# Queries of three attentions: four stacked projections and an on-chip mask, or one projection stacked through DRAM

## The chip, the cores and the metric

The kernel runs on one core of one Trainium2 chip. The metric is the device time of one execution in microseconds (us).

## The reference, cut to what matters

The input is 32 sequences of 64 tokens with 128 features, and a context of the same shape. Two decoder layers follow each other. Among their blocks are three multi-head attentions with 16 heads of 8 features. Each one needs its queries from a 128x128 projection:

```python
# attention 0 (layer 0, self): q, k = split(x @ W_attn.T); causal scores
# attention 1 (layer 0, cross): q = x1 @ Wq.T + bq;  k, v from ctx
# attention 2 (layer 1, cross): q = x4 @ w_q + b_q;  k, v from ctx
scores = einsum('bhqd,bhkd->bhqk', q, k) * 8 ** -0.5
att = softmax(scores)
y = einsum('bhqk,bhkd->bhqd', att, v)
```

The other blocks (a ternary convolution feed-forward, two single-head attentions, eight dense experts at the end of layer 1, six layer norms) are untouched.

## The kernel before

**Chunks and blocks.** The 2048 tokens are four chunks of 512 tokens. `build` runs `chunk_block` four times, once for chunk 0 and three times in a loop. `experts_block` then follows for the last chunk. The expert feed-forward of chunk c is cut into steps and interleaved with the attention work of chunk c+1: the table `PLACES` (line 78) says how many steps run at each named place, in the program order of every engine. At "queries0" there are three steps, at "queries1" and "queries2" one each, in a multi-head attention one per iteration. In chunk 0 there are no experts yet. Instead ACT and POOL split the expert weights w1e (2 MB, loaded by SP at line 636) and w2e (2 MB, line 656) into halves there.

**Streams.** In a chunk all attention work is done for two streams s0 and s1 of 256 tokens each, alternately. Every engine runs its instructions in the order in which they are written. They wait for each other only by semaphores. The order of each engine is written out by hand.

**Numbers as halves.** fp32 values enter f16 matmuls as a high half (f16 of the value) and a low half (the rest). For the scores, queries and keys are "stacked": 32 partitions carry one head's 8 features, four combinations of halves each. `qs` has 128 partitions x 4 groups g x 512 tokens.

**Queries.** `project_queries` (line 702) multiplies the same 256 tokens with four 128x128 fp32 weight blocks of `wq`, whose columns repeat each feature four times, and puts the four results into quarters of two PSUM banks (`stacked_bank`, line 592). `mask_queries` (line 1015, ACT) computes for each of the four the f16 value where a per-partition mask is 1 and zero elsewhere. `stack_queries` (line 1195, DVE) subtracts this from the PSUM value and writes `qs`. So a partition gets either the high half or the low half. `scores` on PE waits for all four of `stack_q` (line 775). Per attention and stream these are four fp32 projections, four ACT and four DVE instructions. There are twelve such places: three attentions in each of four chunks.

**Keys.** Keys are projected once. ACT writes the high half (line 992 or 994), DVE the low half (line 1186 or 1188) into `kh` or `kh1`, and `stack_keys` (line 640) on the SP queue moves them: two DMAs write them twice into a DRAM scratch (line 645), SP waits until both have landed, and four DMAs of 64 KB read them back into `ks` in the stacked order (line 649). SP does this for stream 0 and then stream 1 of key 0, of key 1 and of key 2, in that order. Keys 0 and 1 are projected at the start of the chunk, key 2 after attention 0. The SP queue ends with the loads of the next chunk (line 1881) and the store of the last one.

**Multi-head attention.** Iteration i of `multi_head` computes the scores of a quarter of the stream (PE), the row maximum (DVE, line 1219), the shift (DVE, line 1227), the exponential (ACT, line 1042), the transposition (PE, line 750), its halves (ACT line 1035, DVE line 1235) and the product with the values (PE, lines 766 and 767). In iteration 0, PE waits for the queries of s0 and of s1 in this order. DVE does both row maxima ahead of both shifts.

**Prologue.** ACT's DMA queue loads the constants, rows, columns, `wp` (17 blocks of 128 columns), `wq` (12 blocks), `wg` and `b2`. DVE waits for the small ones of these at line 483.

Of the kernel before, what the change touches and what calls it, by code (L numbers as in the profile page):

```python
# [23 lines left out]
F16 = mybir.dt.float16  # L24
# [34 lines left out]
WEIGHTS = ["k0", "k1", "v1", "o1", "rq", "rk", "rqs", "rks", "rv", "ro",  # L59
           "k2", "v2", "o2", "fq", "fk", "fv", "fo"]  # L60
ATTENTIONS = 3

COLS = ["k1", "v1", "k2", "v2", "fq", "fk"]
QCOL, B1COL = len(COLS), len(COLS) + 2 * G

# [4 lines left out]
          "cos": (448, 64), "sin": (512, 64), "is_lo": (576, 1)}  # L70
NCONST = 577
# [69 lines left out]
def allocate(nc, ctx):  # L141
# [17 lines left out]
    k.wq = sb("wq", [P, ATTENTIONS * G * P])  # L159
# [8 lines left out]
    k.qcol_lo = sb("qcol_lo", [P, 2 * G])  # L168
# [12 lines left out]
    k.qs = sb("qs", [P, G, CT], F16)  # L181
    k.ks0 = sb("ks0", [P, G, 4, CT], F16)
# [107 lines left out]
    k.q_masked = sems("q_masked")  # L290
# [54 lines left out]
    assert k.last_sem.num - k.first_sem.num == 137  # L345
# [5 lines left out]
def shared_buffers(nc, k):  # L351
# [13 lines left out]
    k.q_lo = [k.pt[:, s, 0].rearrange("p l (g t) -> p (l g) t", t=ST) for s in STREAMS]  # L365
    k.xdup = [k.sx[:, s, 0, :].rearrange("p (b d) -> p b d", d=D) for s in STREAMS]
    k.ssx, k.sp = ([t[:, s, 0, 0:ST].rearrange("p (t m) -> p t m", m=P) for s in STREAMS] for t in (k.sx, k.pr))
    k.k_scratch = [[nc.dram_tensor(f"k_scratch{n}{s}", (4 * P, ST), F16, kind="Internal").ap() for s in STREAMS]
                   for n in range(3)]
# [24 lines left out]
def prologue(nc, k, ins):  # L394

    with ExitStack() as ctx:
# [9 lines left out]
        with nc.Block() as block:  # L406
# [12 lines left out]
            def _(act):  # L419
# [4 lines left out]
                act.dma_start(k.wq[:], ins["wq"]).then_inc(k.w_in, 16)  # L424
# [7 lines left out]
                act.wait_ge(k.w_in, 16 * 3)  # L432
# [32 lines left out]
            def _(dve):  # L465
# [20 lines left out]
                step(V.tensor_scalar(k.qcol_lo[:], k.cols[:, QCOL:QCOL + 2 * G], k.const("is_lo"), None, ALU.mult))  # L486
# [74 lines left out]
def chunk_block(nc, k, ins, chunk, out=None, before=None):  # L561
# [30 lines left out]
    def stacked_bank(s, g):  # L592

        return (bank_s(s), bank_t(s))[g // 2][:, g % 2 * ST:g % 2 * ST + ST]

# [35 lines left out]
    with nc.Block() as block:  # L631

        @block.sync
        def _(sp):
# [4 lines left out]

            def stack_keys(n, s, hl, stacked):  # L640
# [5 lines left out]
                sp.wait_ge(k.spread_k[s], 32 * (n + 1))  # L646
# [21 lines left out]
        def _(pe):  # L668
# [1345 lines left out]
```

## Time and profile before

| | |
|---|---|
| median of 3 runs | 846.78 us (845.61 to 855.09) |
| profiled execution | 845.3 us, span 843.2 us |
| PE busy (matmul) | 608.5 us, 72% of the span |
| DVE busy | 580.2 us, 69% |
| ACT busy | 442.0 us, 52% |
| POOL busy | 274.1 us, 33% |
| mean granted TensorE clock | 0.87 |
| DMA | 29.33 MB, mean 35 GB/s |

Busy shares are means over stages with different limits. "Idle before, releaser" in a row is the time that the engine stood still ahead of it, and what ended the wait. x2 means two instructions merged into one row. The granted clock is a share of 2.4 GHz.

### The profile page before, as it was taken

The page shows a single profiled execution, that of the slowest core. Times are in us where ns is not written, and L with a number is a line of the kernel's source. Part 1 is how long each engine was busy: PE and PEld are TensorE (multiplying, and loading weights), DVE is VectorE, ACT ScalarE, POOL GpSimd, SP SyncE. Part 2 cuts the span into 40 slices and gives each one's busy share as a digit, 9 for nine tenths or more (in the row PEclk, how much of TensorE's full clock was granted, in tenths as well). Part 3 has the DMA queues.
Part 4 walks back from the last instruction along what each step waited for, and adds up shares of the span by engine and source line. Part 5 has one row for each costly group of instructions (what it writes and reads, how often), then busy time and mean ns, then how long its engine had stood idle before and what let it go on. Part 6 is the DMA issues. An engine that isn't in the chain of part 4 may idle for free. (4 is left out here: it accounts for less than half of the span.)

```text
span 843.2 us, 13210 instructions
## 1 busy us (share of the span) xinstructions
PE 608.5 (72%) x4634; PEld 362.6 (43%) x4634; DVE 580.2 (69%) x1458; ACT 442.0 (52%) x885; POOL 274.1 (33%) x265
## 2 busy tenths in 40 slices
PE   0564765666979789683979788774878788784994
PEld 0433524444545335453545335453545335453331
DVE  6777866583896755674887755774978655764895
ACT  1553622352776555561867656552958555552551
POOL 6422041101142424332142425332242424231474
PEclk9976766687898899997899999996989899887998
DMA  9424000002301000002310000003310000002000
GB/s 255 138 64 140 12 0 1 0 2 63 101 23 29 1 1 1 0 2 78 95 42 16 2 0 1 1 1 90 89 51 1 2 0 1 1 1 76 0 1 12
DMA packets 41987, 29.33 MB, mean 35 GB/s; under 512 B 3577, under 2 KB 40449, under 8 KB 41538
## 3 DMA queue, kind: packets, MB, share of 16 engines
q1 hardware_dynamic: 41042, 25.97, 10.7%
q10 hardware_dynamic: 880, 2.50, 0.9%
q8 instruction: 41, 0.67, 0.3%
q14 instruction: 24, 0.20, 0.1%
HBM read 21.11 MB, written 7.34 MB: 34 GB/s over the span
## 5 line engine op out<-in xcount | busy, mean ns | idle before, releaser
L1850 POOL TENSOR_TENSOR hh<-r,hh 128x512 f16<-128x512 f32 x104 | 120.9, 1164 | 307.6 <-ACT hh L1727 295.2
L1724 ACT ACTIVATE r<-pZ,cols 128x512 f32<-128x512 f32 x102 | 70.3, 689 | 52.0 <-PE pZ L1613 49.2
L1042 ACT ACTIVATE pr<-sx 128x512 f32<-128x512 f32 x96 | 57.1, 632 | 31.1 <-DVE sx L1227 31.1
L1219 DVE TENSOR_REDUCE mx<-pS 128x8 f32<-128x512 f32 x96 | 62.2, 685 | 8.2 <-PE pS L739 7.9
L717 PE MATMUL pG<-consts,x 128*128 128x128 f32 x80 | 22.4, 376 | 62.4 <-DVE x L1304 53.9
L750 PE MATMUL pT<-consts,pr 128*128 128x128 f32 x384 | 57.5, 290 | 11.8 <-DVE pt L1235 9.9
L1533 POOL TENSOR_TENSOR rstd<-ve,half 128x2 f32<-128x2 f32 x40 | 28.9, 723 | 113.2 <-DVE ve L1296 112.3
L1235 DVE TENSOR_TENSOR pt<-pT,pt 128x512 f16<-128x512 f32 x96 | 61.8, 682 | 0.1
L1227 DVE TENSOR_TENSOR sx<-pS,mx 128x512 f32<-128x512 f32 x96 | 61.4, 681 | 0.0
L1727 ACT CAST hh<-r 128x512 f16<-128x512 f32 x96 | 59.3, 618 | 3.1
L1035 ACT CAST pt<-pT 128x512 f16<-128x512 f32 x96 | 52.5, 585 | 10.5 <-PE pT L750 10.4
L750 PEld LDWEIGHTS pT<-consts,pr 128*128 128x128 f32 x384 | 43.1, 146 | 27.2 <-ACT pr L1042 17.8
L739 PE MATMUL pS<-ks,qs 128*64 128x256 f16 x384 | 39.1, 297 | 18.2 <-DVE qs L1205 13.7
L1611 PE MATMUL pY<-hh,w2e 128*128 128x512 f16 x112 | 45.4, 406 | 8.9 <-DVE ym L1794 8.4
L1857 POOL TENSOR_TENSOR acc<-acc,ym 128x512 f32<-128x512 f32 x32 | 43.2, 1351 | 25.6 <-DVE ym L1794 25.6
L1304 DVE TENSOR_SCALAR x<-z,mv,rstd 128x128 f32<-128x128 f32 x80 | 41.6, 560 | 11.9 <-POOL rstd L1533 11.7
L1002 ACT COPY xT<-pG 128x256 f32<-128x256 f32 x32 | 11.9, 372 | 66.2 <-PE pG L717 66.2
L1611 PE MATMUL pZ<-x6h,w1e 128*128 128x512 f16 x107 | 43.4, 405 | 4.1 <-ACT r L1724 2.9
L766 PE MATMUL pG<-vb,pt 128*64 128x36 f16 x768 | 43.2, 191 | 2.8 <-DVE pt L1235 2.4
L1612 PE MATMUL pY<-hh,w2e 128*128 128x512 f16 x112 | 45.0, 402 | 0.0
L1613 PE MATMUL pY<-hh,w2e 128*128 128x512 f16 x112 | 45.0, 402 | 0.0
L1205 DVE SCALAR_TENSOR_TENSOR qs<-pS,cols,pt 128x256 f16<-128x256 f32 x32 | 14.0, 479 | 44.6 <-ACT pt L1021 44.3
(229 smaller groups left out, 1525.5 us busy)
## 6 DMA issues: line engine op xcount, KB each, us to landing
k_scratch<-kh SPq DMA_DIRECT2D x48, 128.0 KB, 2.0
ks<-k_scratch SPq DMA_DIRECT2D x96, 64.0 KB, 2.0
sx<-in_x SPq DMA_DIRECT2D x20, 128.0 KB, 3.0
hh<-in_w1e SPq DMA_DIRECT2D x1, 2048.0 KB, 8.7
hh<-in_w2e SPq DMA_DIRECT2D x1, 2048.0 KB, 8.7
xT<-in_xT SPq DMA_DIRECT2D x10, 128.0 KB, 2.4
cT<-in_cT SPq DMA_DIRECT2D x10, 128.0 KB, 2.6
x<-in_x SPq DMA_DIRECT2D x5, 256.0 KB, 3.1
```

The lines of the kernel that those rows point to most:

```text
L750: last = nc.tensor.transpose(bank_t(s)[:, p * P:(p + 1) * P], k.pr[:, s, n % 2, p * P:(p + 1) * P], ident)
L1035: nc.scalar.copy(k.pt[:, s, n % 2, 0, :], bank_t(s)).then_inc(k.probs_hi[s], 1)
L1042: nc.scalar.activation(k.pr[:, s, n % 2, :], k.sx[:, s, n % 2, :], ACT.Exp, scale=scale_mha).then_inc(k.exps[s], 1)
L1219: V.tensor_reduce(k.mx[:, s, n % 2, :], bank_s(s).rearrange("p (h s) -> p h s", s=S), AX_X, ALU.max).then_inc(k.row_max[s], 1)
L1227: V.tensor_tensor(k.sx[:, s, n % 2, :].rearrange("p (h s) -> p h s", s=S), bank_s(s).rearrange("p (h s) -> p h s", s=S), k.mx[:, s, n % 2, ...
L1235: V.tensor_tensor(k.pt[:, s, n % 2, 1, :], bank_t(s), k.pt[:, s, n % 2, 0, :], ALU.subtract).then_inc(k.probs_lo[s], 1)
L1611: nc.tensor.matmul(o, a[0], b[0], start=start, stop=False)
L1612: nc.tensor.matmul(o, a[0], b[1], start=False, stop=False)
L1613: return nc.tensor.matmul(o, a[1], b[0], start=False, stop=stop)
L1724: nc.scalar.activation(bufs[b % len(bufs)], banks[n % len(banks)], ACT.Relu, bias=col).then_inc(k.up_read, 1)
L1727: nc.scalar.copy(k.hh[:, e % 2, j, 0, :], bufs[b % len(bufs)]).then_inc(k.h_hi, 1)
L1850: Q.tensor_tensor(k.hh[:, e % 2, j, 1, :], bufs[b % len(bufs)], k.hh[:, e % 2, j, 0, :], ALU.subtract).then_inc(k.h_lo, 1)
```

## The change

The queries are projected once per stream, as an fp32 matmul into the stream's first bank, with three more blocks in `wp` in place of the twelve of `wq`. ACT takes the high half and DVE the low half, once each, into a new buffer `qh`. SP then writes each half twice into a new DRAM scratch (four DMAs of 64 KB per stream) and, when they have landed, reads the stacked order back with one DMA of 256 KB per stream. PE waits for that DMA. The queries' stacking stands on the SP queue behind key 0 and ahead of key 1 for attention 0, and behind key 2 for attentions 1 and 2. The mask column, its bias columns and their instruction in the prologue are gone.

```diff
-WEIGHTS = ["k0", "k1", "v1", "o1", "rq", "rk", "rqs", "rks", "rv", "ro",
-           "k2", "v2", "o2", "fq", "fk", "fv", "fo"]
+WEIGHTS = ["q0", "k0", "q1", "k1", "v1", "o1", "rq", "rk", "rqs", "rks", "rv", "ro",
+           "q2", "k2", "v2", "o2", "fq", "fk", "fv", "fo"]
...
-    k.wq = sb("wq", [P, ATTENTIONS * G * P])
-    k.qcol_lo = sb("qcol_lo", [P, 2 * G])
+    k.qh = sb("qh", [P, 2, CT], F16)
...
-                act.dma_start(k.wq[:], ins["wq"]).then_inc(k.w_in, 16)
...
-                step(V.tensor_scalar(k.qcol_lo[:], k.cols[:, QCOL:QCOL + 2 * G], k.const("is_lo"), None, ALU.mult))
...
+            def stack_queries(m):
+
+                for s in STREAMS:
+                    sp.wait_ge(k.q_lo[s], m + 1)
+                    dst = k.q_scratch[m][s].rearrange("(d a b) t -> a b d t", a=2, b=2)
+                    for c in range(2):
+                        for twin in range(2):
+                            sp.dma_start(dst[c, twin], toks(k.qh[:, c], s)).then_inc(k.spread_k[s], 16)
+                    spreads[s] += 64
+                for s in STREAMS:
+                    sp.wait_ge(k.spread_k[s], spreads[s])
+                    src = k.q_scratch[m][s].rearrange("(g p) t -> p g t", g=G)
+                    sp.dma_start(toks(k.qs[:], s), src).then_inc(k.stack_q[s], 16)
...
             for n, hl, stacked in ((0, k.kh, k.stack_k0), (1, k.kh1, k.stack_k1), (2, k.kh, k.stack_k2)):
                 for s in STREAMS:
                     stack_keys(n, s, hl, stacked)
+                if n == 0:
+                    stack_queries(0)
                 if n == 1 and before is None:
                     sp.wait_ge(k.expert_w_lo, PIECES)
                     sp.dma_start(k.hh_f32, ins["w2e"]).then_inc(k.expert_w_in, 16)
+            for m in (1, 2):
+                stack_queries(m)
...
-            def project_queries(m, s):
-
-                for g in range(G):
-                    cols = slice((G * m + g) * P, (G * m + g + 1) * P)
-                    last = mm(stacked_bank(s, g), k.wq[:, cols], part(k.xT, s), True, True)
-                last.then_inc(k.bank_filled[s], 1)
...
-                            pe.wait_ge(k.stack_q[s], G * (m + 1))
+                            pe.wait_ge(k.stack_q[s], 16 * (m + 1))
...
-                project_queries(0, s)
+                project("q0", k.xT, bank_s(s)[:, 0:ST], s)
...
-            def mask_queries(m, s):
+            def queries_hi(m, s):
 
                 act.wait_ge(k.bank_filled[s], filled(f"q{m}"))
-                for g in range(G):
-                    c = G * (m - 1) + g
-                    bias = 0.0 if m == 0 else k.qcol_lo[:, c:c + 1]
-                    nc.scalar.activation(k.q_lo[s][:, g, :], stacked_bank(s, g), ACT.Identity, scale=k.const("is_lo"),
-                                         bias=bias).then_inc(k.q_masked[s], 1)
+                bank, dst = bank_s(s)[:, 0:ST], toks(k.qh[:, 0], s)
+                if m == 0:
+                    i = nc.scalar.copy(dst, bank)
+                else:
+                    i = nc.scalar.activation(dst, bank, ACT.Identity, bias=k.col(f"q{m}"))
+                i.then_inc(k.q_hi[s], 1)
...
-            def stack_queries(m, s):
-
-                for g in range(G):
...
+            def queries_lo(m, s):
+
+                dve.wait_ge(k.q_hi[s], m + 1)
+                bank, hi, dst = bank_s(s)[:, 0:ST], toks(k.qh[:, 0], s), toks(k.qh[:, 1], s)
+                if m == 0:
+                    i = V.tensor_tensor(dst, bank, hi, ALU.subtract)
+                else:
+                    i = V.scalar_tensor_tensor(dst, bank, k.col(f"q{m}"), hi, ALU.add, ALU.subtract)
+                i.then_inc(k.q_lo[s], 1)
```

## Rows read from the trace of the kernel before

**Rows 1.** The page's busy times: us, share of the span, instructions.

```profile
PE 608.5 (72%) x4634; PEld 362.6 (43%) x4634; DVE 580.2 (69%) x1458; ACT 442.0 (52%) x885; POOL 274.1 (33%) x265
```

**Rows 2.** Windows: stretch, length, PE, PEld, DVE, ACT, POOL busy, granted clock, DMA, GB/s.

```profile
338.00:352.00 14.00, 8.06 (x35) 5.45 (x33) 8.20 (x26) 6.12 (x13) 5.46 (x7) 0.88 0.00 1
352.00:366.00 14.00, 12.93 (x144) 7.78 (x145) 13.99 (x27) 11.79 (x23) 3.47 (x3) 1.00 0.00 1
```

**Rows 3.** Timeline, chunk 1, key 0: start, us, engine, line, operation, idle before.

```profile
209.82 1.20 PE L680 MATMUL pS<-xT,wp 128*128 128x256 f32 x2
...
211.91 0.89 SPq L645 DMA_DIRECT2D k_scratch<-kh  x2
...
214.29 1.75 SPq L649 DMA_DIRECT2D ks<-k_scratch  x4
```

**Rows 4.** Timeline, chunk 1, queries of attention 2, into its iteration 1.

```profile
344.32 1.91 PE L680 MATMUL pS<-xT,wq 128*128 128x256 f32 x4
...
348.65 0.88 DVE L1205 SCALAR_TENSOR_TENSOR qs<-pS,cols,pt 128x256 f16<-128x256 f32 x2 [4.87 <-ACT pt L1021]
...
352.18 1.29 DVE L1219 TENSOR_REDUCE mx<-pS 128x8 f32<-128x512 f32 x2
352.32 0.41 PE L739 MATMUL pS<-ks,qs 128*64 128x256 f16 x4 [1.41 <-DVE qs L1205]
...
354.58 1.29 DVE L1219 TENSOR_REDUCE mx<-pS 128x8 f32<-128x512 f32 x2
```

**Rows 5.** Timeline, chunk 3, the same place.

```profile
721.50 1.92 PE L680 MATMUL pS<-xT,wq 128*128 128x256 f32 x4
...
730.10 1.29 DVE L1219 TENSOR_REDUCE mx<-pS 128x8 f32<-128x512 f32 x2
```

**Rows 6.** Timeline, queries of attention 0 in chunks 1 and 2.

```profile
222.24 0.76 DVE L1202 TENSOR_TENSOR qs<-pS,pt 128x256 f16<-128x256 f32 x2
...
227.75 0.69 DVE L1219 TENSOR_REDUCE mx<-pS 128x8 f32<-128x512 f32 x1 [0.32 <-PE pS L739]
...
412.52 0.76 DVE L1202 TENSOR_TENSOR qs<-pS,pt 128x256 f16<-128x256 f32 x2
...
415.77 1.28 DVE L1219 TENSOR_REDUCE mx<-pS 128x8 f32<-128x512 f32 x2
```

**Rows 7.** Timeline, chunk 0: SP's queue, attention 0's start, attention 1's start.

```profile
41.70 2.83 SPq L649 DMA_DIRECT2D ks<-k_scratch  x4
...
46.36 0.58 PE L680 MATMUL pS<-causalb,identb 128*128 128x512 bf16 x1 [4.47 <-issue]
...
47.56 0.69 DVE L1219 TENSOR_REDUCE mx<-pS 128x8 f32<-128x512 f32 x1 [4.54 <-PE pS L739]
...
69.19 0.36 SPq L656 DMA_DIRECT2D hh<-in_w2e  x1
...
78.67 1.75 SPq L649 DMA_DIRECT2D ks<-k_scratch  x4
...
82.47 1.29 DVE L1219 TENSOR_REDUCE mx<-pS 128x8 f32<-128x512 f32 x2
...
83.04 1.75 SPq L649 DMA_DIRECT2D ks<-k_scratch  x4
...
85.10 1.29 DVE L1219 TENSOR_REDUCE mx<-pS 128x8 f32<-128x512 f32 x2
```

**Rows 8.** DMA issues: destination<-source, queue, count, KB each, median us to landing.

```profile
ks<-k_scratch SPq DMA_DIRECT2D x96, 64.0 KB, 2.0
...
x<-in_x SPq DMA_DIRECT2D x5, 256.0 KB, 3.1
...
wp<-in_wp ACTq DMA_DIRECT2D x1, 1088.0 KB, 8.8
...
wq<-in_wq ACTq DMA_DIRECT2D x1, 768.0 KB, 11.6
```

**Rows 9.** Timeline, prologue: the first DVE instruction behind the small loads.

```profile
15.84 0.15 DVE L484 TENSOR_SCALAR scal<-rows 128x1 f32<-128x1 f32 x1 [4.99 <-DMA b<-in_b]
```

More of the change, by code:

```diff
@@ L69 @@
 CONSTS = {"ident": (0, 128), "mean": (128, 128), "causal": (256, 64), "block": (320, 128),
-          "cos": (448, 64), "sin": (512, 64), "is_lo": (576, 1)}
-NCONST = 577
+          "cos": (448, 64), "sin": (512, 64)}
+NCONST = 576
 FILLS = ["k0", "k1", "v1", "v2", "mc", "q0", "k2", "x1", "q1", "o1", "y1", "xq", "x3",
@@ L289, in allocate @@
     k.spread_k = sems("spread_k")
-    k.q_masked = sems("q_masked")
+    k.q_hi = sems("q_hi")
+    k.q_lo = sems("q_lo")
     k.stack_q = sems("stack_q")
@@ L344, in allocate @@
     k.last_sem = k.m_ln_done = sem("m_ln_done")
-    assert k.last_sem.num - k.first_sem.num == 137
+    assert k.last_sem.num - k.first_sem.num == 139
     shared_buffers(nc, k)
@@ L368, in shared_buffers @@
     k.k_scratch = [[nc.dram_tensor(f"k_scratch{n}{s}", (4 * P, ST), F16, kind="Internal").ap() for s in STREAMS]
+                   for n in range(3)]
+    k.q_scratch = [[nc.dram_tensor(f"q_scratch{n}{s}", (4 * P, ST), F16, kind="Internal").ap() for s in STREAMS]
                    for n in range(3)]
@@ L636, in _ @@
                 sp.dma_start(k.hh_f32, ins["w1e"]).then_inc(k.expert_w_in, 16)
+            spreads = [0, 0]
+            def stack_queries(m):
[10 more added lines that the diff above has]
+                    sp.dma_start(toks(k.qs[:], s), src).then_inc(k.stack_q[s], 16)
             def stack_keys(n, s, hl, stacked):
@@ L645, in stack_keys @@
                     sp.dma_start(dst[twin], toks(hl[:], s)).then_inc(k.spread_k[s], 16)
-                sp.wait_ge(k.spread_k[s], 32 * (n + 1))
+                spreads[s] += 32
+                sp.wait_ge(k.spread_k[s], spreads[s])
                 src = k.k_scratch[n][s].rearrange("(g j p) t -> j p g t", g=G, j=4)
@@ L850, in _ @@
                 pe.wait_ge(k.copy_done[s], copied("x1"))
-                project_queries(1, s)
+                project("q1", k.xT, bank_s(s)[:, 0:ST], s)
             experts("queries1")
@@ L939, in _ @@
                 pe.wait_ge(k.copy_done[s], copied("x4"))
-                project_queries(2, s)
+                project("q2", k.xT, bank_s(s)[:, 0:ST], s)
             experts("queries2")
@@ L1091, in _ @@
             for s in STREAMS:
-                mask_queries(0, s)
+                queries_hi(0, s)
             experts("queries0")
@@ L1101, in _ @@
             for s in STREAMS:
-                mask_queries(1, s)
+                queries_hi(1, s)
             experts("queries1")
@@ L1152, in _ @@
             for s in STREAMS:
-                mask_queries(2, s)
+                queries_hi(2, s)
             experts("queries2")
@@ L1364, in _ @@
             for s in STREAMS:
-                stack_queries(0, s)
+                queries_lo(0, s)
             experts("queries0")
@@ L1376, in _ @@
             for s in STREAMS:
-                stack_queries(1, s)
+                queries_lo(1, s)
             experts("queries1")
@@ L1499, in _ @@
             for s in STREAMS:
-                stack_queries(2, s)
+                queries_lo(2, s)
             experts("queries2")
@@ L1968 @@
     rq, rk = t(a["L1_attn_wq"]), t(a["L1_attn_wk"])
-    feature = (np.arange(G * P) // (4 * HD) * HD + np.arange(G * P) // 4 % HD)
-    queries = {0: t(a["L0_attn_W_attn"][:D]), 1: t(a["L0_xattn_Wq"]), 2: a["L1_xattn_w_q"]}
     blocks = {
+        "q0": t(a["L0_attn_W_attn"][:D]), "q1": t(a["L0_xattn_Wq"]), "q2": a["L1_xattn_w_q"],
         "k0": t(a["L0_attn_W_attn"][D:]),
@@ L1978 @@
     columns = {"k1": "L0_xattn_bk", "v1": "L0_xattn_bv",
-               "k2": "L1_xattn_b_k", "v2": "L1_xattn_b_v", "fq": "L1_ffn_bq", "fk": "L1_ffn_bk"}
+               "k2": "L1_xattn_b_k", "v2": "L1_xattn_b_v", "fq": "L1_ffn_bq", "fk": "L1_ffn_bk",
+               "q1": "L0_xattn_bq", "q2": "L1_xattn_b_q"}
     consts, sel = _constants()
@@ L1985 @@
         "wp": np.concatenate([blocks[n] for n in WEIGHTS], axis=1),
-        "wq": np.concatenate([queries[m][:, feature] for m in range(ATTENTIONS)], axis=1),
         "wg": a["L1_ffn_Wg"],
@@ L1993 @@
         "cols": np.concatenate([a[columns[n]].reshape(D, 1) for n in COLS]
-                               + [t(a[n][feature].reshape(G, P)) for n in ("L0_xattn_bq", "L1_xattn_b_q")]
                                + [t(a["L1_ffn_b1"].reshape(EXPERTS * EB, P))], axis=1),
```

20 lines of the change are left out of this document (3 added, 17 removed).

## The prediction

> **What bounds the kernel now.** I read the busy times of the page first: PE is busy for 72% of the span and DVE for 69%, so neither fills it [rows 1]. Stages with different limits alternate, and the windows show two of them [rows 2]. From 352 to 366 us, inside multi-head attention 2 of chunk 1, DVE is busy 13.99 of 14.00 us: the attention runs at DVE's rate. From 338 to 352 us, where x4 is normalised, transposed and its queries are made, DVE is busy 8.20 of 14 us and PE 8.06. No engine is full there, so the chain of waits sets the time. The reader should see that a later start of an attention moves all that follows: DVE has no room inside it in which to catch up, and every later stage needs its result. So I compare, at each of the twelve places, when DVE can start the row maximum of stream 1, because both shifts stand behind it.
>
> **What goes.** At such a place PE loses six of eight fp32 projections, ACT six of eight masks and DVE six of eight subtractions. At attentions 1 and 2 these were the chain: the projections start at 344.32, the first `qs` at 348.65 after an idle time of 4.87 us that ACT's mask ended, the row maxima at 352.18 [rows 4]. In time from the first projection (t), stream 1's row maximum started at t + 8.5 (the second of a pair of 1.29 us). In chunk 3 the same takes 730.10 + 0.65 - 721.50 = 9.25 [rows 5]. There are seven such places that are priced this way (two in each of chunks 1 to 3, and attention 2 of chunk 0), so I take the mean of these two, 8.9.
>
> **What comes.** The nearest rows for the new chain are those of key 0 [rows 3]. Its projection starts at 209.82 and SP issues at 211.91, behind ACT's high and DVE's low half: 2.1 us. One subtraction takes 0.44 with a bias [rows 4] and 0.38 without [rows 6]. With as much again for ACT's I take t + 2.25. Stream 1 is ready at about t + 3.1, while SP is still busy with stream 0. On SP two spreads take 0.89 and four gathers 1.75, 0.44 each although one carries 128 KB and the other 64. So I take 0.45 for each of the eight spreads: stream 0 is issued at t + 4.05 and stream 1 at t + 5.85. The keys' spreads have landed 214.29 - 212.80 = 1.5 us behind the end of their issue. So stream 0's gather can be issued at once at t + 5.85 and stream 1's at t + 7.3. It carries 256 KB in one DMA. The nearest rows are 2.0 us for 64 KB from the scratch and 3.1 us for 256 KB of x, and the second is issued behind eight other loads [rows 8]. I take 2.4, nearer to the first because here only one or two DMAs are ahead. The ends are 2.0 and 3.1. Then come a semaphore and stream 1's scores. At 352.32 PE starts them and the row maximum follows 0.5 us later, at the lower clock more. I take 0.8 for both. Stream 1's row maximum starts at t + 10.5, against 8.9: 1.6 us later. Seven places give **+11.3 us** (7 x 1.62). The round trip, from SP's first issue to the landing of stream 1, is 9.7 - 2.25 = 7.45 us.
>
> The Trainium skill ("DMA: Bandwidth & Descriptors", anatomy of one DMA) gives about 2.0 us plus bytes over 436 GB/s for a DMA and says that most of it is the receipt of the write, heaviest for HBM. That rule speaks against this change. By it, as an estimate for a path that isn't this queue's, the 256 KB gather would take 2.6 us and a 64 KB spread 2.15 us, and the forecast would be some 5 us higher over twelve places.
>
> **Attention 0 in chunks 1 to 3.** Here DVE is held by older work until d = 222.24 or 412.52 [rows 6], in both kernels. From there the low halves take 0.42 each, SP issues from d + 0.45 to d + 4.05, stream 1's gather goes at d + 5.5 and lands at d + 7.9. The causal matmul goes ahead of the scores after the wait: 46.36 to 47.56 in chunk 0, 1.2 us [rows 7]. Stream 1's row maximum starts at d + 9.15. Before it was d + 5.5 in chunk 1 and d + 3.9 in chunk 2 (415.77 + 0.64), and I take chunk 3 like chunk 2. That is 3.65 + 5.25 + 5.25: **+14.2 us**. SP has issued key 0 ahead of d. Key 1, now behind the queries on SP, comes about 6 us later. That costs nothing, because attention 1 is the first to need it, over 30 us on. Key 2's issue is as before.
>
> **Chunk 0** is where the SP queue itself is late [rows 7]. SP ends the issue of key 0 at 44.53 (41.70 + 2.83, held up by the load of w1e). Eight spreads last until 48.1, stream 1's gather goes at 49.5, lands at 51.9, and 1.35 later (1.2 and the semaphore) the row maximum starts: 53.3 against 47.56, **+5.7 us**. At attention 1 the queries stand behind key 2, whose spreads stand behind the 2 MB of w2e: issued at 69.19, key 2's first gather at 78.67, its second at 83.04, issued by 84.8. Before, no query waited for that. Now eight spreads last to 88.4, stream 1's gather goes at 89.85, lands at 92.25, and the row maximum starts at 93.05 against 83.1: **+9.9 us**, all in times of before, as the shift of 5.7 moves both alike.
>
> **Prologue.** The first DVE work behind the loads waits until 15.84 for `b2`, issued behind `wq` [rows 9]. 768 KB go and three blocks (192 KB) come. `wp`, issued just ahead of `wq`, lands after 8.8 us and `wq` after 11.6 [rows 8], so its 768 KB cost about 2.8 us, and 576 KB less are 2.1: **-2.0 us**. The ends are nothing, if SP's own loads end the prologue, and 2.8.
>
> **The clock.** PE now stands idle before each attention. In chunk 0, after such idle time, iteration 0 takes 85.10 - 82.47 = 2.63 us, and at the full clock 354.58 - 352.18 = 2.40 [rows 4, 7]. I take 0.2 us at each of twelve places, **+2.5 us**. Below, it is nothing, where the clock was low already. Above, it is 1.2 us a place, if several iterations run at 1.2 GHz.
>
> **The sum** is 11.3 + 14.2 + 5.7 + 9.9 - 2.0 + 2.5 = 41.6 us. The profiled execution took 845.3 us (span 843.2), 1.5 below the median, so I expect **887 us**. What hides six of eight instructions of each engine is the round trip itself: it now ends last.
>
> **Rivals.**
> - *The round trip is short enough (not slower).* Place: SP's issue of eight spreads ahead of PE's wait. If issue took no time on the path, a trip would be 1.45 + 2.4 = 3.85 us in place of 7.45, 3.6 us less at twelve places, 43 us: 844. The point of decision is a trip of about 3.9 us on average. A stream of keys takes 4.1 us from its first spread's issue to the end of its gathers' issue (211.91 to 216.04), landing not counted [rows 3], so this has little for it. Below 3.2 us it would be faster by over 1%.
> - *Small DMAs are cheap.* If a spread of half the bytes cost half the issue, 0.22, the trip would be 1.8 us shorter: 887 - 21 = 866. Against it: the gathers of 64 KB cost as much as the spreads of 128 KB.
> - *Half is caught up.* DVE and ACT have time during the trip, and expert steps placed before the attention are done sooner. If that gave back half of the delay in chunks 1 to 3, it would be 23.9 / 2 = 12 us less: 875. Against it stands DVE's 13.99 of 14.00.
> - *Worse.* 3.1 us for the gather adds 8.4, and a low clock through the first iterations 12 more: 899 to 908.
>
> **Chances.** The forecast has 65%, "worse" 15, "small DMAs" 8, "caught up" 7, "short trip" 5. The forecast's own range is 880 to 896 by the gather's ends. To hold 8 in 10 with the halves of its neighbours it becomes 870 to 904. 1% (8.5 us) is about what a measurement of this kernel tells from no change. Only the short trip ends inside or below it: faster 0.03, same 0.05, slower 0.92.
>
> **What would show it.** The queries' `qs` DMA of stream 1 should be issued about 5 us after stream 0's first spread and PE should stand idle until it lands. The row maximum of stream 1 should come at t + 10.5 and at d + 9.15. In chunk 0, attention 1 should start only after key 2's gathers, some 10 us later beyond the shift. DVE's wait in the prologue should end near 14. The prediction is wrong if the issues take far less than 0.45 each, if SP is held by anything but w2e, or if attentions that start late end on time.

## The result, and the profile after

The changed kernel takes 906.18 us (median of 4 runs, 904.5 to 906.98), beside 846.19 us (843.47 to 855.09) for the kernel before on the same chip. The ratio is 1.069, with a 95% interval of 1.063 to 1.074: some 60 us slower. The profiled execution took 905.85 us with a span of 903.8, against 843.2. The difference of the spans, 60.6 us, is what is divided up below. The mean granted clock fell from 0.870 to 0.787.

From the page of the changed kernel: busy times, one group (line, engine, operation, destination<-source, count | busy, mean ns | idle before, releaser), and the two new kinds of DMA (count, KB each, median us to landing).

```profile
PE 612.1 (68%) x4490; PEld 345.0 (38%) x4490; DVE 550.3 (61%) x1385; ACT 412.4 (46%) x813; POOL 273.4 (30%) x265
...
L747 PE MATMUL pS<-ks,qs 128*64 128x256 f16 x384 | 46.6, 353 | 61.6 <-DMA qs<-q_scratch 58.7
...
q_scratch<-qh SPq DMA_DIRECT2D x96, 64.0 KB, 1.6
qs<-q_scratch SPq DMA_DIRECT2D x24, 256.0 KB, 2.9
```

Against [rows 1] DVE and ACT have 30 us less to do each. PE has 144 matmuls fewer and is busy 3.6 us longer. Fewer instructions and more busy time at once can only be slower ones: that is the first sign that the clock matters more than the forecast had it. PE stood idle ahead of the scores for 61.6 us, and the queries' DMA ended 58.7 of it.

The timeline of the changed kernel at the place of [rows 4], attention 2 of chunk 1 (start, us, engine, line, operation, idle before and releaser):

```profile
367.41 1.91 PE L694 MATMUL pS<-xT,wp 128*128 128x256 f32 x4
...
369.52 3.66 SPq L642 DMA_DIRECT2D q_scratch<-qh  x8
...
373.23 1.55 SPq L647 DMA_DIRECT2D qs<-q_scratch  x2
...
376.08 0.64 PE L747 MATMUL pS<-ks,qs 128*64 128x256 f16 x4 [4.82 <-DMA qs<-q_scratch]
...
377.58 0.64 PE L747 MATMUL pS<-ks,qs 128*64 128x256 f16 x4 [0.87 <-DMA qs<-q_scratch]
...
378.16 0.61 PE L1617 MATMUL pZ<-x6h,w1e 128*128 128x512 f16 x1
378.27 0.69 DVE L1225 TENSOR_REDUCE mx<-pS 128x8 f32<-128x512 f32 x1 [0.81 <-PE pS L747]
...
380.26 0.64 PE L1619 MATMUL pY<-hh,w2e 128*128 128x512 f16 x1
...
381.52 0.69 DVE L1225 TENSOR_REDUCE mx<-pS 128x8 f32<-128x512 f32 x1 [1.36 <-PE pS L747]
```

Read from t = 367.41. SP starts at t + 2.1, and eight spreads take 3.66 us. The first gather is issued at t + 5.8 and the second at t + 7.0, when stream 1's last spread has landed, and PE can start stream 1 at t + 10.2. Stream 1's row maximum starts at t + 10.86 (forecast t + 10.5). Before it started at t + 8.5. So far all goes nearly as forecast. What the forecast did not have comes next. Between the row maximum of stream 1 and the first of iteration 1 PE runs six expert matmuls, each starting 0.40 to 0.43 us after the last. The next row maximum starts 3.25 us after 378.27. Before, it was 1.80 us: of the pair at 352.18 the second starts at 352.77 in the trace, and the next follows at 354.58 [rows 4].

The windows of the changed kernel around this place (stretch, length, PE, PEld, DVE, ACT, POOL busy, granted clock, DMA share, GB/s):

```profile
366.00:376.00 10.00, 4.62 (x12) 1.73 (x10) 1.84 (x4) 2.28 (x5) 2.48 (x3) 0.50 0.28 82
...
376.00:381.00 5.00, 4.06 (x16) 1.29 (x18) 2.58 (x4) 1.41 (x3) 0.00 (x0) 0.50 0.16 46
```

A granted clock of 0.50 is the lower level, 1.2 GHz. It holds through the wait and through the first iteration behind it. In the comparable stretch of before it was 0.88, and 1.00 in the attention [rows 2]. The Trainium skill ("TensorE: Matmul & The Clock Gate", HAM oscillation) describes this pattern: DMA waits between short pieces of matmul work let the array fall back, and each piece then starts at the low clock. The trace agrees as to the piece behind the wait, with 0.50 for 5 us. But at this place the wait did not make the clock fall. The first four records of the projections take 1.91 us in both kernels, so PE was at 1.2 GHz already when they began. What is missing is the rise: in the kernel before, further projections followed at once, and the third group of four took 1.03 us. Run 2 below has as few projections as the change and no wait, and there the clock is up by iteration 0.

```profile
347.39 1.03 PE L680 MATMUL pS<-xT,wq 128*128 128x256 f32 x4
```

**Where the 60.6 us are.** I followed the start of stream 1's row maximum through all twelve attentions of both kernels, and the first row maximum of iteration 1 beside it. Each shift is counted once, where it arises:

| step | forecast | measured |
|---|---|---|
| prologue | -2.0 | -2.7 |
| chunk 0, attention 0 | +5.7 | +4.35 |
| chunk 0, attention 1 | +9.9 | +10.0 |
| seven places (attentions 1 and 2) | +11.3 | +16.6 |
| attention 0, chunks 1 to 3, from d | +14.2 | +16.15 |
| clock: inside the attentions | +2.5 | +10.5 |
| clock: ahead of attention 0 (single head) | 0 | +6.15 |
| the end | 0 | -0.4 |
| sum | 41.6 | 60.65 |

Not all of the 16.6 us is the trip. From the first projection to stream 1's row maximum the seven places took 10.83 us on average, against 8.67 before, which is 15.1 in all. The rest lies ahead of the projections.

The 6.15 us arise between attention 2 and the next attention 0. There the keys, values and outputs of the single-head attention are projected. Two rows from the timeline of the kernel before:

```profile
376.78 0.60 PE L680 MATMUL pS<-xT,wp 128*128 128x256 f32 x2
...
378.29 0.42 DVE L1512 TENSOR_TENSOR kh<-pG,rows 128x256 f32<-128x256 f32 x1 [1.84 <-PE pG L680]
```

The same instructions in the timeline of the changed kernel:

```profile
403.75 1.06 PE L694 MATMUL pS<-xT,wp 128*128 128x256 f32 x2
...
406.55 0.42 DVE L1518 TENSOR_TENSOR kh<-pG,rows 128x256 f32<-128x256 f32 x1 [3.35 <-PE pG L694]
```

0.60 and 1.06 us for two matmul records are the two levels of the clock. The change touches nothing here, and DVE's wait goes from 1.84 to 3.35 us. The 6.15 us are what is left over in this stretch and were put down to the clock as a whole: in the three chunks its granted clock was 0.81, 0.83 and 0.86 before and 0.72, 0.79 and 0.79 after.

### The profile page after: what moved, and what is told of

The parts are those of the page before. It is cut to its first block and busy times, and to the rows that moved or that the text cites. A ratio compares the mean times of both kernels' runs of the same rounds, so it can differ in the third digit from the quotient of the medians.

```text
span 903.8 us, 12896 instructions
## 1 busy us (share of the span) xinstructions
PE 612.1 (68%) x4490; PEld 345.0 (38%) x4490; DVE 550.3 (61%) x1385; ACT 412.4 (46%) x813; POOL 273.4 (30%) x265
## 5 line engine op out<-in xcount | busy, mean ns | idle before, releaser
L1730 ACT ACTIVATE r<-pZ,cols 128x512 f32<-128x512 f32 x102 | 70.0, 686 | 64.6 <-PE pZ L1619 61.6
L747 PE MATMUL pS<-ks,qs 128*64 128x256 f16 x384 | 46.6, 353 | 61.6 <-DMA qs<-q_scratch 58.7
L758 PE MATMUL pT<-consts,pr 128*128 128x128 f32 x384 | 60.9, 302 | 10.3 <-DVE pt L1241 9.8
L1241 DVE TENSOR_TENSOR pt<-pT,pt 128x512 f16<-128x512 f32 x96 | 61.6, 679 | 0.3 <-ACT pt L1044 0.3
L1044 ACT CAST pt<-pT 128x512 f16<-128x512 f32 x96 | 52.7, 585 | 17.3 <-PE pT L758 16.6
L758 PEld LDWEIGHTS pT<-consts,pr 128*128 128x128 f32 x384 | 46.7, 155 | 26.2 <-ACT pr L1051 14.6
L694 PE MATMUL pS<-xT,wp 128*128 128x256 f32 x112 | 46.7, 545 | 14.6 <-PEq L405 13.7
L747 PEld LDWEIGHTS pS<-ks,qs 128*64 128x64 f16 x384 | 18.5, 128 | 95.5 <-DMA qs<-q_scratch 67.9
L1617 PE MATMUL pY<-hh,w2e 128*128 128x512 f16 x112 | 48.4, 432 | 8.8 <-DVE ym L1800 8.4
L1617 PE MATMUL pZ<-x6h,w1e 128*128 128x512 f16 x107 | 47.5, 444 | 7.2 <-DVE gTh L1775 3.9
L1618 PE MATMUL pY<-hh,w2e 128*128 128x512 f16 x112 | 49.0, 437 | 0.0
L1619 PE MATMUL pY<-hh,w2e 128*128 128x512 f16 x112 | 48.4, 433 | 0.0
L1618 PE MATMUL pZ<-x6h,w1e 128*128 128x512 f16 x107 | 47.0, 440 | 0.0
```

What stands on the lines that cost most here:

```text
L747: last = nc.tensor.matmul(bank_s(s)[S * b:S * b + S, 256 * g:256 * g + 256], k.qs[:, 2 * half + g, lo:lo + S], k.ks[m][:, 2 * half + g, :, ...
L758: last = nc.tensor.transpose(bank_t(s)[:, p * P:(p + 1) * P], k.pr[:, s, n % 2, p * P:(p + 1) * P], ident)
L1044: nc.scalar.copy(k.pt[:, s, n % 2, 0, :], bank_t(s)).then_inc(k.probs_hi[s], 1)
L1241: V.tensor_tensor(k.pt[:, s, n % 2, 1, :], bank_t(s), k.pt[:, s, n % 2, 0, :], ALU.subtract).then_inc(k.probs_lo[s], 1)
L1617: nc.tensor.matmul(o, a[0], b[0], start=start, stop=False)
L1618: nc.tensor.matmul(o, a[0], b[1], start=False, stop=False)
```

## Experiments

All ratios are to the kernel before, from runs on the same chip. Iteration 0 means the time from stream 1's row maximum to the first of the next iteration: 1.80 us before and 3.25 after, at attentions 1 and 2 of chunks 1 to 3. Where a text says 1.75 it means the same 1.80. Times of single stages are from the one profiled execution of each kernel.

**1. Matmuls that nobody needs, during the wait.** If the clock is what made the first iteration long, PE work during the wait must shorten it.

```diff
             def multi_head(m, stack_k):
+                for d in range(10):
+                    mm(bank_t(d % 2), k.identb[:], k.causalb[:, None, :].to_broadcast([P, HEADS // 2, S]), True, True)
                 for i in range(STEPS + 2):
```

> The changed kernel, with ten extra bf16 matmuls of 128x512 on PE ahead of each multi-head attention; they write a free PSUM bank and nobody reads it. PE stood idle 4.8 us there before the DMA landed, and ten such matmuls take about 4.3 us at 1.2 GHz, so they should delay nothing. Theory (the clock): the time behind the DMA trip was lost because PE came out of the wait at 1.2 GHz. Then iteration 0 of attentions 1 and 2 (3.25 us from the second row maximum to the next first one, against 1.75 before) goes back to about 1.8 to 2.2, the mean granted clock rises from 0.787 to 0.84 or more, and the time falls by 10 to 16 us, to 890 to 896. Rival (contention or traffic of the new DMAs slows the engines): the time stays at 906 within 2 us, whatever the clock.

Measured: 894.75 us, ratio 1.056 (1.049 to 1.064), 11 us less than the changed kernel, as expected. But the mean granted clock only rose to 0.829 where 0.84 was expected, and iteration 0 went from 3.25 to values between 1.80 and 3.25. The timeline of this kernel says why:

```profile
369.63 2.32 PE L694 MATMUL pT<-causalb,identb 128*128 128x512 bf16 x10
...
375.00 0.41 PE L747 MATMUL pS<-ks,qs 128*64 128x256 f16 x4 [3.04 <-DMA qs<-q_scratch]
...
376.44 0.64 PE L747 MATMUL pS<-ks,qs 128*64 128x256 f16 x4 [1.02 <-DMA qs<-q_scratch]
```

The ten are over at 371.95. PE is idle for another 3.04 us, starts at 2.4 GHz (0.41 for four scores) and has fallen by stream 1 (0.64). So some of the gain is the clock's, and ten are too few to hold it. In the trace 4.7 of the 11 us come inside the attentions and 4.9 in the stretches ahead of the projections and of d.

**2. No trip at attentions 1 and 2.** The projections and halves stay, and PE waits for the low half in place of the DMA. The kernel leaves out the stacking of these queries, and the scores read those of attention 0.

```diff
-            for m in (1, 2):
-                stack_queries(m)
...
-                            pe.wait_ge(k.stack_q[s], 16 * (m + 1))
+                            pe.wait_ge(k.stack_q[s], 16)
+                            pe.wait_ge(k.q_lo[s], m + 1)
```

> The changed kernel without the DMA trip at attentions 1 and 2: they take the stacked queries of attention 0, and PE waits for the low halves of the new queries in place of the DMA. Projection and halves are still made once. Theory (the trip ends last at every place): stream 1's row maximum comes about 4 us behind the projection's start instead of about 10.9, which is 6.9 x 7 = 48 us, some 14 at attention 1 of chunk 0 where SP's queue is late, and 8 of low clock with them: 835 to 842, so below the kernel before. Rival (something else ends nearly as late, expert steps or DVE's older work): 860 or more.

Measured: 838.93 us, ratio 0.990 (0.983 to 0.997), as expected. Iteration 0 is 1.80 at all six places. Chunk 1, attention 2 in its timeline:

```profile
341.41 1.91 PE L692 MATMUL pS<-xT,wp 128*128 128x256 f32 x4
...
345.18 0.93 PE L745 MATMUL pS<-ks,qs 128*64 128x256 f16 x8
...
345.87 1.29 DVE L1224 TENSOR_REDUCE mx<-pS 128x8 f32<-128x512 f32 x2 [1.52 <-PE pS L745]
```

Stream 1's row maximum starts 5.1 us after the projection (4 expected, as a step of the experts goes ahead on PE), in place of 10.86 with the trip. Eight trips at 5.76 us hold 46 of the 67 us between this kernel and the changed one. At attention 1 of chunk 0 the row maximum gains 14.8, 9 more than one trip, as no query stands behind key 2 there. Most of the rest is iteration 0, six times 1.45 us. The four attentions 0 still make their trip: the shift against before grows by 3.5, 4.0, 5.5 and 7.5 us there (1.65, 5.3, 7.8 and 9.2 in the changed kernel).

**3. Queries 1 ahead of w2e and key 2 on SP.**

```diff
                 for s in STREAMS:
                     stack_keys(n, s, hl, stacked)
-                if n == 0:
-                    stack_queries(0)
+                stack_queries(n)
                 if n == 1 and before is None:
```

> The changed kernel with one order of SP's queue changed: the queries of attention 1 are stacked ahead of the load of w2e and of key 2. Only chunk 0 should feel it. Theory (SP's queue held them there): the row maximum of stream 1 at attention 1 of chunk 0 moves from 94.6 to about 87 us, the time falls by 7 to 8 us to about 898.5, and no other chunk changes. Rival (w2e comes late in its place and stalls ACT in chunk 0, or key 2 comes late for attention 2): 904 to 907.

Measured: 892.22 us (888.81 to 899.41), ratio 1.054 (1.045 to 1.063), 14 us less where 7 to 8 were expected. SP's queue in chunk 0 of this kernel, and the row maximum of stream 1:

```profile
79.23 3.67 SPq L642 DMA_DIRECT2D q_scratch<-qh  x8
82.94 1.53 SPq L647 DMA_DIRECT2D qs<-q_scratch  x2
84.52 0.51 SPq L667 DMA_DIRECT2D hh<-in_w2e  x1
...
88.37 0.69 DVE L1222 TENSOR_REDUCE mx<-pS 128x8 f32<-128x512 f32 x1 [1.19 <-PE pS L744]
```

In the changed kernel the order and the times were these:

```profile
79.38 1.74 SPq L659 DMA_DIRECT2D ks<-k_scratch  x4
83.81 1.75 SPq L659 DMA_DIRECT2D ks<-k_scratch  x4
85.60 4.05 SPq L642 DMA_DIRECT2D q_scratch<-qh  x8
89.70 1.68 SPq L647 DMA_DIRECT2D qs<-q_scratch  x2
...
94.64 0.69 DVE L1225 TENSOR_REDUCE mx<-pS 128x8 f32<-128x512 f32 x1 [0.76 <-PE pS L747]
```

The row maximum starts 6.3 us earlier, which is the mechanism and about its size. At attention 2 of chunk 0 the gain is 4.5. The other 10 us came in chunks 1 to 3, with a clock of 0.809 in place of 0.787. They came in the stretches between the attentions, where both kernels have the same code, and not in iteration 0, which is still 2.88 to 3.11. The longest of these stretches in chunk 2, from the last row maximum of attention 2 to d, in windows of the changed kernel and of this one:

```profile
389.30:441.13 51.83, 31.88 (x297) 22.92 (x295) 29.30 (x93) 20.84 (x51) 11.74 (x12) 0.79 0.18 53
```

```profile
383.49:431.91 48.42, 29.25 (x297) 20.48 (x295) 29.26 (x93) 20.77 (x51) 11.75 (x12) 0.84 0.19 55
```

3.4 us less, with a clock of 0.84 in place of 0.79. Why an earlier start in chunk 0 brings this is not settled. So a time of the whole kernel can move by 10 us through the clock of stages that an edit does not touch, and the next runs are read by place.

**4. Two spreads of 128 KB in place of four of 64 KB.**

```diff
-                    for c in range(2):
-                        for twin in range(2):
-                            sp.dma_start(dst[c, twin], toks(k.qh[:, c], s)).then_inc(k.spread_k[s], 16)
-                    spreads[s] += 64
+                    for twin in range(2):
+                        sp.dma_start(dst[twin], toks(k.qh[:], s)).then_inc(k.spread_k[s], 16)
+                    spreads[s] += 32
```

> The changed kernel with two spreads of 128 KB per stream, as the keys have, in place of four of 64 KB: same bytes, half the issues. Theory (issue time on SP is on the path, 0.46 us each, and the gathers share the engines): 1.1 to 1.85 us less at each of twelve places, 884 to 893. Rival (the bytes and the landings set the trip, not the issues): under 0.5 us per place, 900 or more.

Measured: 889.67 us, ratio 1.050 (1.043 to 1.058), 16.5 less, in the expected range. Chunk 1, attention 2 of this kernel:

```profile
364.08 2.51 SPq L641 DMA_DIRECT2D q_scratch<-qh  x4
366.87 1.76 SPq L646 DMA_DIRECT2D qs<-q_scratch  x2
...
371.91 0.69 DVE L1224 TENSOR_REDUCE mx<-pS 128x8 f32<-128x512 f32 x1 [0.75 <-PE pS L746]
```

From SP's first issue to the row maximum it is 7.83 us, in place of 378.27 - 369.52 = 8.75. Half the DMAs take 0.92 us off the path and not half of 3.66: a spread of 128 KB costs 0.63 to issue here, and it lands 2.2 us after its issue in place of 1.6. The expectation had 1.1 to 1.85 us a place, so its size was wrong although the time fell into the range. Over twelve places 0.92 is 11 us, and in the trace the paths give 10.2. Another 8.5 came ahead of the projections and of d, as in run 3, and that part was luck. The rival of the prediction that called small DMAs cheap is refuted: 64 KB cost 0.46 to issue and twice the bytes 0.63, and the keys' spreads of 128 KB 0.44 [rows 3].

**5. and 6. Twenty in place of ten, and all three together.** The sixth has the edits of 3 and 4 and fourteen extra matmuls.

```diff
-                for d in range(10):
+                for d in range(20):
```

> As the run with ten extra matmuls ahead of each attention, but twenty. With ten, the clock rose to 2.4 GHz during them, they ended early (2.32 us for all ten), PE stood idle 3.04 us more and was back at 1.2 GHz for iteration 0. Theory (the clock): twenty reach nearly to the landing, iteration 0 of attentions 1 and 2 in chunks 1 to 3 falls from 3.25 to about 1.8 us at nearly all six places (with ten, at one place only), and the time falls by another 4 to 8 us, from 894.8 to 887 to 891. Where the clock stays low they last 8.5 us and delay the scores by 2 to 3 us: a place or two. Rival (iteration 0 is long because stream 1's queries land 1.5 us behind stream 0's, not because of the clock): iteration 0 stays at 2.8 to 3.25 us and the time at 894 or more.

> The changed kernel with all three repairs: queries of attention 1 ahead of w2e and key 2 on SP's queue, two spreads of 128 KB per stream in place of four, and 14 extra matmuls ahead of each attention. If the three causes are separate, the gains add: 14 for the order, 16.5 for the spreads and 11 or more for the clock from 906, so 862 to 867; if order and spreads had won part of theirs by the clock, 868 to 874. In both cases slower than the kernel before: what is left is the trip itself (two landings of about 2 and 3 us). At 850 or less, the trip would be no cost of its own.

Measured: 897.86 us (893.74 to 904.64), ratio 1.061 (1.053 to 1.068), with twenty, and 883.1 us, ratio 1.043 (1.039 to 1.047), with all. Both miss. With twenty, iteration 0 is 1.80 at five of six places, so they hold the clock, and yet the time is no better than with ten. Inside the attentions twenty gain 4.4 us over ten. At attention 0 they begin at 1.2 GHz and outlast the DMA, which costs 3.9 from d to the row maximum. Another 8.4 are lost ahead of d, in the stretch of the single-head attention, and no run shows why. Chunk 1 in the timeline with twenty:

```profile
240.49 5.72 PE L694 MATMUL pT<-causalb,identb 128*128 128x512 bf16 x20
...
246.05 0.38 PE L694 MATMUL pS<-causalb,identb 128*128 128x512 bf16 x1
```

The causal matmul that opens the attention follows without a gap: it waits for the extra ones and no longer for the landing. In the sixth the gains of 14, 16.5 and 11 don't add up. By place, one part does. From the projection or d to the row maximum, runs 3, 4 and 1 took 5.5, 10.2 and 1.6 us off, 17.3 together, and the sixth takes off 18.8. What does not come back are the 11.1, 8.5 and 4.9 us that the three gained in the stretches ahead: there the sixth is 4.1 us slower than the changed kernel.

**7. Extra matmuls in the kernel before.** There PE waits for a layer norm ahead of each of four groups of projections, without any DMA.

```diff
+            for d in range(12):
+                mm(bank_s(d % 2), k.identb[:], k.causalb[:, None, :].to_broadcast([P, HEADS // 2, S]), True, True)
             for s in STREAMS:
                 pe.wait_ge(k.ln_done[s], 4 * TS)
```

> The kernel before, with twelve extra bf16 matmuls of 128x512 ahead of PE's wait for the normalised x1, x3, x4 and x5; they write a free PSUM bank and nobody reads it. PE stood idle 2 to 4 us there, and the projections behind it ran at 1.2 GHz (1.91 us for four records against 1.03 at the full clock). Theory (the clock is worth as much to this kernel as to the changed one): the projections go at 2.4 GHz, about 1 us at each of the two query places and at x3 and x5 per chunk, 10 to 18 us in all, 830 to 838. Rival (the idle time is too long or the projections not on the path): 843 to 850. If the extra matmuls run at 1.2 GHz themselves (chunk 0), they delay the transposes by about 1 us there.

Measured: 826.31 us (824.21 to 828.56), ratio 0.976 (0.972 to 0.980), 4 us below the expected range. This beats both kernels. Its timeline at the place of [rows 4]:

```profile
333.21 2.75 PE L680 MATMUL pS<-causalb,identb 128*128 128x512 bf16 x12
...
338.80 1.03 PE L680 MATMUL pS<-xT,wq 128*128 128x256 f32 x4
...
345.31 1.29 DVE L1227 TENSOR_REDUCE mx<-pS 128x8 f32<-128x512 f32 x2
```

The window around it, with the same columns as above:

```profile
331.00:345.00 14.00, 10.78 (x59) 6.79 (x57) 8.75 (x27) 7.50 (x17) 6.39 (x7) 1.00 0.01 2
```

The first two projections (four records) take 1.03 us in place of 1.91, and stream 1's row maximum starts at t + 7.15 (345.31 + 0.65 - 338.80) in place of t + 8.5. So the work that the change takes away stood in the forecast at the price of the low clock.

**8. and 9. The halves stacked by PE.** The projection and the halves of the changed kernel, without its DMAs: per stream, eight f16 matmuls with matrices of 0 and 1 move the halves to their partitions, and ACT and DVE copy one bank each to `qs`. The ninth adds the extra matmuls of 7.

```diff
+            def stack_queries(m, s):
+                pe.wait_ge(k.q_lo[s], m + 1)
+                for g in range(G):
+                    for half in range(2):
+                        last = mm(stacked_bank(s, g), k.selq[:, g, half, :], toks(k.qh[:, half], s), half == 0, half == 1)
+                last.then_inc(k.bank_filled[s], 1)
```

> The queries stacked by PE with constant 0/1 matrices and no DMA, as in the run that took 833.5 us, but without the extra matmuls ahead of the layer norms. Theory: the extra matmuls were worth 20 us to the kernel before, so this one takes 850 to 855: the on-chip stacking alone repairs the change (906) to about the kernel before (846) and beats it nowhere, because at attention 0 PE has the expert steps behind it at 1.2 GHz. Rival (the stacking keeps the clock up by itself): 833 to 840.

> The changed kernel with no DMA for the queries at all: one fp32 projection and one pair of halves per stream, as in the change, then PE stacks them with eight f16 matmuls by constant 0/1 matrices into the two banks that the kernel before used, and ACT and DVE copy one bank each to the stacked buffer. The twelve extra matmuls ahead of x1, x3, x4 and x5 are in it too. Theory: the path from the projection's start to stream 1's row maximum is about 6 to 7.5 us against 8.9 before and 10.9 with the trip; with the clock's gain 820 to 832, faster than both kernels. Rival (eight more matmuls per stream and the expert step behind them keep PE until then): 834 to 845, no better than the kernel before with the extra matmuls.

Measured: 847.17 us (12 runs), ratio 1.0005 (0.997 to 1.004), and 833.52 us, ratio 0.986 (0.981 to 0.991). The first came out below the expected range, and no different from the kernel before. The second missed its expected 820 to 832 by 1.5, and is 7 us slower than run 7, which has the same extra matmuls. In the first, chunk 0 gains 3.4, 2.3 and 2.9 us at its three attentions (the first with 2.0 of the prologue in it), and attentions 1 and 2 of the later chunks 0.2 to 4.4 each. Attention 0 in chunks 1 to 3 loses 6.5, 8.5 and 7.9, as much as with the DMAs (5.3, 7.8, 9.2). So the loss at attention 0 is not a price of DMA alone. There the halves can only be made when DVE's older work ends (d), and any stacking starts then, while before the projections and masks were done by then. In the kernels with DMAs it is the landing that PE waits for. Here it is also PE's own order: the stacking stands ahead of the expert steps of "queries0", so these wait for the halves too and then run between the stacking and the scores. In chunk 2 (d = 406.94), DVE's last copy to `qs`, the first expert matmul on w1e and the last causal matmul follow each other in the timeline:

```profile
411.05 0.69 DVE L1230 CAST qs<-pT 128x512 f16<-128x512 f32 x1 [1.02 <-PE pT L682]
...
412.95 0.61 PE L1641 MATMUL pZ<-x6h,w1e 128*128 128x512 f16 x1
...
417.58 0.61 PE L682 MATMUL pS<-causalb,identb 128*128 128x512 bf16 x1
```

`qs` is complete at 411.74, and stream 1's scores start at 418.12, 6.4 us later. With the expert steps ahead of the stacking, where PE stood idle for 4.03 us, some of the loss might go. That order was not tried, so these two runs are no bound for stacking on the chip.

**10. and 11. Changed kernel with extra matmuls in both places.** First twelve per layer norm and fourteen per attention, then twelve, and ten at attention 0, twenty-four at attentions 1 and 2.

```diff
             def multi_head(m, stack_k):
+                for d in range(24 if m else 10):
+                    mm(bank_t(d % 2), k.identb[:], k.causalb[:, None, :].to_broadcast([P, HEADS // 2, S]), True, True)
                 for i in range(STEPS + 2):
```

> The changed kernel with extra matmuls at both kinds of place: 14 ahead of each attention and 12 ahead of PE's wait for x1, x3, x4 and x5, as the kernel before had them in the run that took 826.3 us. Theory: the change's 60 us are a trip that ends last (about 44 us by the row maxima of the two traces) and a lower clock (about 16). Then with the clock held up in both kernels only the trip is left, and this one takes 826 + 44 = 870, within 5. Rival (the clock comes back by the low windows elsewhere, in the keys and in attention 0, or the extra matmuls run at 1.2 GHz and delay the scores): 880 or more. Second rival (the trip's own share is smaller than the row maxima say): 860 or less.

> The changed kernel with extra matmuls ahead of the layer norms' transposes as before (12 each), and ahead of the attentions 10 at attention 0 and 24 at attentions 1 and 2, so that they end about when the DMA lands. The run with 14 took 888.4 us: they ran at 2.4 GHz in 3.2 us, PE then stood idle until the landing, and iteration 0 still took 2.9 to 3.25 us at five of six places. Theory: what is left of the clock's share sits there, 1.2 to 1.5 us at each of these, so this one takes 880 to 883, and the rest (54 to 57 us above the 826 of the kernel before with the same extra matmuls) is the trip. Rival (the long run of matmuls delays the scores as much as it gives): 886 or more.

Measured: 888.38 us, ratio 1.049 (1.044 to 1.053), and 881.6 us, ratio 1.041 (1.035 to 1.048). In the tenth the theory fell and the rival came: iteration 0 was 2.85 to 3.25 at five of six places. The timeline of the tenth, attention 2 of chunk 1:

```profile
367.40 3.18 PE L694 MATMUL pT<-causalb,identb 128*128 128x512 bf16 x14
...
372.94 0.41 PE L747 MATMUL pS<-ks,qs 128*64 128x256 f16 x4 [2.35 <-DMA qs<-q_scratch]
```

The eleventh at the same place:

```profile
361.83 1.32 PE L694 MATMUL pS<-xT,wp 128*128 128x256 f32 x4
...
364.06 5.34 PE L694 MATMUL pT<-causalb,identb 128*128 128x512 bf16 x24
...
370.08 0.41 PE L747 MATMUL pS<-ks,qs 128*64 128x256 f16 x4 [0.67 <-DMA qs<-q_scratch]
```

With a gap of 0.67 us ahead of the scores in place of 2.35, iteration 0 is 1.80 at five of six places (3.01 at the sixth). This is the cleanest test of the clock term, and the time is in the expected range. Of the two kernels with high clocks, 0.881 here and 0.899 in the seventh, the one with the trip takes 881.6 us and the one without 826.3: **55 us**, by the ratios too. The spans of the two traces lie 51.9 us apart. Between the projection or d and stream 1's row maximum it is 53.9, and the other stretches give a little back. The low clock alone, then, is not what makes the change slow. Stream 1's row maximum starts at t + 10.0 here (371.86 - 361.83) and at t + 7.15 there.

## Why the prediction missed its range

The direction and the mechanism held: the trip through DRAM ends last, and DVE does not catch up behind it. The time came out 19 us above the forecast of 887, and 2 us above the range's end of 904.

- **The clock was the step that failed.** I took 0.2 us at each of twelve places, +2.5 us. The timeline gives +10.5 inside the attentions and +6.15 ahead of attention 0, 16.7 together. I had read the 0.2 from chunk 0 [rows 7]. Nothing changes there: iteration 0 is the same before and after. But chunk 0 has no expert steps. In chunks 1 to 3 six expert matmuls lie between the scores of two iterations and take 0.42 each in place of 0.22, and the excess, 1.3 to 1.7 us in an attention 1 or 2 and 0.6 in an attention 0, goes straight onto DVE's path. My upper bound of 1.2 us a place was below the first, and it stopped at the attention's end, while the low level showed up in the single-head stage too. "Worse", which had 15%, had the right mechanism, and its 899 to 908 hold the measured time: its 12 us more for the clock stand against 14.15 measured, and its 8.4 for the gather against 7.25 more at the seven places and attention 0 together. The forecast also took the idle time as what would bring the low clock. At the place shown PE was at the low clock before the wait, and the wait kept it there.
- **The trip.** Seven places gave 16.6 in place of 11.3 and attention 0 16.15 in place of 14.2. SP's share was right: eight spreads in 3.66 us, 0.46 each, from t + 2.1. The gather's landing was mis-sized. I took 2.4, and the median is 2.9. At the place shown stream 0's lands 2.80 us after its issue. Stream 1's is issued at 374.41, 0.3 earlier than forecast, and lands at 377.54, 3.13 later; over the twelve places that is 2.9 to 3.5. My upper end of 3.1 was about what stream 1 takes. With 0.3 given back, the landing leaves 0.3 to 0.4 of the miss at a place, 2.3 us of the 5.3 at the seven. Another 1.5 are the old path, which was 8.67 on average and not 8.9: I had averaged two places, and one of them is the longest. The rest lies ahead of the projections. The rule of the Trainium skill ("DMA: Bandwidth & Descriptors", anatomy of one DMA), used as an estimate, gives 2.6 us for 256 KB, nearer than my 2.4 for the gather, and for a 64 KB spread 2.15, where the trace has 1.6.
- **Attention 0** started as forecast, from DVE's d. In chunk 2 the low halves, SP's issues and the row maximum follow each other, in the changed kernel, as:

```profile
441.13 0.75 DVE L1209 TENSOR_TENSOR qh<-pS,qh 128x256 f16<-128x256 f32 x2
441.58 3.66 SPq L642 DMA_DIRECT2D q_scratch<-qh  x8
445.29 1.56 SPq L647 DMA_DIRECT2D qs<-q_scratch  x2
...
451.02 0.69 DVE L1225 TENSOR_REDUCE mx<-pS 128x8 f32<-128x512 f32 x1 [0.90 <-PE pS L747]
```

  That is d + 9.9 against d + 9.15. Stream 1's gather is issued at d + 5.35 and lands 3.27 later, 0.7 more than the forecast in all. Key 1's move behind the queries showed no cost.
- **Chunk 0** was right for attention 1 (+10.0 against +9.9: SP's order, as run 3 then showed) and 1.35 too high for attention 0.
- **Prologue.** -2.7 against -2.0. DVE's wait ends 2.5 us earlier, at 13.37, as this row after shows against [rows 9]:

```profile
13.37 0.15 DVE L482 TENSOR_SCALAR scal<-rows 128x1 f32<-128x1 f32 x1 [2.51 <-DMA b<-in_b]
```

- **The rivals.** The short trip, small DMAs being cheap, and half being caught up were all wrong. None of the shifts of a trip is given back inside an attention in the table above.

One more reason weighs on the whole method. I priced the old path at the clock that it had [rows 4] and the new one with the same engine times. But trip and clock don't separate. Where the extra matmuls raise the clock, the old path at the place shown shrinks by 1.35 us (8.5 to 7.15) and the new one by 0.83 (10.86 to 10.03), as its DMA legs don't shrink. So curing the clock in both kernels leaves 55 of the 60 us, although 16.7 us of the plain pair's difference show as low clock. Both readings are right, each for its pair.

**Open.** Which idle gaps cost the clock is not settled. The single-head stage has gaps of the same length in both kernels, and the level there differs, even between run 3 and the changed kernel. Nor is the larger part of run 3's gain explained, or what the stretches ahead of the attentions gain in runs 1, 3 and 4 and lose in 5 and 6. Stacking on the chip with the expert steps placed ahead of it was not measured.

## What to carry to other kernels

Work taken off engines was worth nothing here, as a DMA round trip took its place on the path: count the trip from the first issue on its queue to the last landing (8 us here for two streams), with the queue's order and with the queue's own waits between its DMAs. Then price the clock at which PE comes out of the wait, with all the PE work that lies in the first iteration behind it, and not from a stage that lacks that work. A tuned kernel whose PE idles briefly ahead of a critical step can gain from matmuls that nobody needs (846 to 826 us here). At the attentions of the changed kernel they held the clock where they ended 0.67 us ahead of the scores and not where they ended 2.35 or 3.04 ahead, and they delayed the scores where they outlasted the wait. Last, compare two versions place by place: single stages with unchanged code moved by several us between these runs.

## What the hardware showed

- SP takes 0.46 us to issue a spread of 64 KB, 0.63 for one of 128 KB in run 4 and 0.44 for the keys' of 128 KB [rows 3]. The two gathers of 256 KB took 0.43 and 0.37 us to issue, no more than a spread of a quarter of the bytes. The number of DMAs matters more than their size on the queue.
- Two gathers of 256 KB issued 1.18 us apart (SP waits between them for stream 1's spreads) land 2.80 and 3.13 us behind their issue and let PE start 1.5 us apart.
- Fourteen matmuls, over 2.35 us ahead of the scores, left PE at 2.4 GHz for stream 0's scores and at 1.2 GHz behind them, where the trace of run 10 has 0.64 for four scores of stream 1. Twenty-four, over 0.67 us ahead, left it at 2.4 GHz through iteration 0.
- The DVE work was cut by 30 us and ACT's by 30, and the time rose by 60.
